# Sixteen-state scan with router and experts: new positions for all side work, and six products by C on VectorE

## The chip, the core and the metric

One core of one Trainium2 chip runs the whole program as one launch. The metric is device time in microseconds, the median of three runs. The engines are named as in the profile: PE is TensorE, PEld its weight loads, DVE VectorE, ACT ScalarE, POOL GpSimd, SP the engine that issues most DMAs.

## What is computed

The input x has 4 sequences of 1024 tokens of 256 numbers. A mamba layer with 512 inner channels and 16 states is followed by a residual and a norm, then by a mixture of 8 experts (two per token), a residual and a norm. Cut to what matters here:

```
xp, res = split(x @ W_in.T)
xc = silu(conv4(xp) + conv_b)
B, C, dt = split(xc @ W_x.T);   dt = softplus(dt * W_dt + b_dt)
for t:                                   # per token, channel e, state n
    h[e, n] = exp(A[n] * dt[e]) * h[e, n] + dt[e] * B[n] * xc[e]
    y[e]    = sum over n of h[e, n] * C[n]  +  D[e] * xc[e]
x = layernorm(x + silu(y + res) @ W_out.T)
x = layernorm(x + experts(x))            # top 2 of 8 by softmax
```

## The kernel before

The tokens are cut into 8 blocks of 512; a sequence is two blocks, so every odd block carries the state of the even one before it. Channels lie on partitions, four groups (c = 0 to 3) of 128. One block is 16 steps, one per state n, and each step has four quarter slots q, one per channel group; (n, q) names a slot. A value such as (17, 1) is slot (1, 1) of the next block. The engines go through the steps in order, each with its own instruction stream:

- **ScalarE** (scale, L967, and decays, L983) makes for step n + 2 the inputs u times B (four activations) and the decays exp(A dt) (one over all four groups). Its side work stands between the scales, at (n, sub): projections and z out of PSUM, the exp and log of softplus, the two silus with their table loads, copies.
- **TensorE** (drive, L641) transposes u B into PSUM bank d_ps, four matmuls a slot, two slots ahead of the scans at most. It then sums states (sum_states, L653): the products h C are transposed and added up in y_ps, in quarters whose slots the table SUM_FINE gives (64 entries, slot number 4 n + q). Gate products (x W_in for res, L669), skip (D xc, L676), in and out projections, router logits and ranks stand at slots of PE_AT (function between, L866).
- **VectorE** scans (L1290): h = decay * h + d_ps, one instruction per slot. Side work at DVE_AT: taps of the convolution (L1301), softplus sums (add_sizes, L1334), step size times input (inputs, L1345), residual and its statistics, the router's pick (L1372), low_size (L1306).
- **GpSimd** multiplies h by the C row (times_c, L1630 to L1644), one instruction per half of the groups, two a step. Besides: the low halves of expert weight pieces at steps of PIECE_STEPS, router arithmetic, and eight row sends a block, each an indirect DMA (send_rows, L1665).
- **SP** loads a C row for step n + 2 when the product that used the ring slot is done (load_c, L534), moves weight pieces, and at the steps of SP_AT loads the residual's input (x_tok), stores B and C of the next block and loads x for the block after.

Beside the scans of block i run the front of block i + 1 (convolution, projections, softplus, transposes), the input projections of i + 2, the back of i - 1 (silu of y, out projection, norm) and the router and placing of i - 2. Each bank of PSUM for this side work (m_ps, two banks, and y_ps before the first block) is handed from use to use in the order of the positions (BANK_OF, bank_counts). The last block has tables of its own (PE_LAST, DVE_LAST, ACT_LAST, POOL_LAST); there is no front left, and there some products by C run on VectorE (DVE_PRODUCTS, product, L1447: half of a state's product, and the slot it stands at). What is left behind the last scan runs in the functions end.

A ring of 5 slots holds h: a scan of state n waits until the sums of state n - 5 are done. Rings of 3 hold inputs, decays and C rows. After the scan stage 71 slots of 128 rows go through the experts, then the last norm. Neither is touched by the change.

Of the kernel before, what the change touches and what calls it, by code (L numbers as in the profile page):

```python
# [49 lines left out]
def setup(nc, d, t):  # L50
    with ExitStack() as ctx:
# [44 lines left out]
        def _(dve):  # L96
# [55 lines left out]
PE_LAST = {'turn0': (0, 0),
           'turn1': (4, 1),
           'logits': (4, 3),
           'ranks': (8, 2),
           'turn_y': ((2, 2), (2, 2), (2, 3), (4, 0)),
           'out0': ((6, 1), (6, 1), (6, 3), (6, 3), (7, 3), (8, 0), (8, 0), (8, 1)),
           'out1': ((9, 3), (9, 3), (10, 1), (10, 1), (10, 3), (10, 3), (11, 0), (11, 0)),
           'gate': ((5, 0), (7, 2), (8, 2), (9, 0), (9, 0), (11, 3), (12, 1), (12, 3)),
           'skip': ((5, 0), (6, 2), (9, 2), (11, 2)),  # L160
           'turn_again': ((14, 0), (14, 1)),
           'logits_again': ((14, 3), (15, 0), (15, 2), (15, 3)),
           'ranks_again': (16, 0)}
DVE_LAST = {'residual': ((8, 2), (11, 0)),
            'variance': (11, 1),
            'pick': (5, 0),
            'rank': (8, 2),
            'sum': (8, 3),
            'invert': (11, 1),
            'place': (13, 2),  # L170
# [5 lines left out]
ACT_LAST = {'yt_copy': (2, 5),  # L176
            'turned': ((1, 1), (3, 1)),
            'silu': (2, 1),
            'exp': (7, 2),
            'normed': (13, 5),  # L180
            'turned_again': ((14, 0), (15, 4)),
            'exp_again': (16, 0)}
# [2256 lines left out]
```

## Time and profile before

| | us |
|---|---|
| median of 3 runs (1405.22 to 1406.02) | 1405.8 |
| the profiled execution, its own time | 1405.61 |
| its span, first to last instruction | 1404.0 |
| scans of blocks 0 to 7 (VectorE's first to last) | 40.5 to 838.6 |
| from the last scan to the last row sent | 838.6 to 883 |
| experts | to 1385 |
| last norm | to 1404 |

Over the whole span TensorE is busy 1280.7 us (91%), VectorE 1100.1 (78%), ScalarE 994.1 (71%), GpSimd 1055.9 (75%). The page's chain of work that ended last covers only the last norm here, 1% of the span, so the scan stage is read from the busy time by stretch, the groups by line, and the timeline. The three costliest groups of the scan stage are GpSimd's products by C (253, 602.5 us), VectorE's scans (512 in two forms, 611 us) and ScalarE's scales (508, 329.9 us) with its decays (127, 253.2 us).

In the views by stretch a busy time is the union of an engine's instructions. For TensorE that includes the pipeline's latency, so the distance of the starts of consecutive instructions is the better measure of a matmul's price.

### The profile page before, as it was taken

The page shows a single profiled execution, that of the slowest core. Times are in us where ns is not written, and L with a number is a line of the kernel's source. Part 1 is how long each engine was busy: PE and PEld are TensorE (multiplying, and loading weights), DVE is VectorE, ACT ScalarE, POOL GpSimd, SP SyncE. Part 2 cuts the span into 40 slices and gives each one's busy share as a digit, 9 for nine tenths or more (in the row PEclk, how much of TensorE's full clock was granted, in tenths as well). Part 3 has the DMA queues.
Part 4 walks back from the last instruction along what each step waited for, and adds up shares of the span by engine and source line. Part 5 has one row for each costly group of instructions (what it writes and reads, how often), then busy time and mean ns, then how long its engine had stood idle before and what let it go on. Part 6 is the DMA issues. An engine that isn't in the chain of part 4 may idle for free. (4 is left out here: it accounts for less than half of the span.)

```text
span 1404.0 us, 28840 instructions
## 1 busy us (share of the span) xinstructions
PE 1280.7 (91%) x8807; PEld 1089.2 (78%) x8808; DVE 1100.1 (78%) x1835; ACT 994.1 (71%) x1364; POOL 1055.9 (75%) x921
## 2 busy tenths in 40 slices
PE   5799899999999999999997995699999999999990
PEld 2477788788778787877886884599999999999980
DVE  6879989899899899899798896666655666566654
ACT  6899999999989999999999864243334333443344
POOL 3488799799989999999999997455555555555545
PEclk9799999999999999999999997799999999999995
DMA  8532132132232232332322337424555723522216
GB/s 280 180 92 80 57 120 81 57 121 84 79 112 88 83 120 74 106 109 81 98 80 88 109 99 271 114 43 116 121 156 148 208 41 66 148 41 41 34 21 247
DMA packets 91017, 150.75 MB, mean 107 GB/s; under 512 B 10892, under 2 KB 43276, under 8 KB 90928
## 3 DMA queue, kind: packets, MB, share of 16 engines
q1 hardware_dynamic: 73216, 121.24, 26.9%
q0 software_dynamic: 16704, 27.29, 9.8%
q10 hardware_dynamic: 1008, 1.07, 0.3%
q8 instruction: 51, 0.84, 0.2%
q14 instruction: 38, 0.31, 0.1%
HBM read 100.79 MB, written 48.78 MB: 107 GB/s over the span
## 5 line engine op out<-in xcount | busy, mean ns | idle before, releaser
L1644 POOL TENSOR_TENSOR arena<-arena 128x1024 f32<-128x1024 f32 x253 | 602.5, 2397 | 7.7 <-DVE arena L1290 1.5
L648 PEld LDWEIGHTS d_ps<-ident,arena 128*128 128x128 f32 x2048 | 242.5, 143 | 150.5 <-issue 67.1
L648 PE MATMUL d_ps<-ident,arena 128*128 128x128 f32 x2048 | 318.8, 279 | 40.2 <-DVE arena L1290 34.0
L967 ACT ACTIVATE arena<-u_tok,b_tok 128x512 f32<-128x512 f32 x508 | 329.9, 713 | 14.0 <-PE d_ps L648 12.0
L1290 DVE TENSOR_TENSOR_SCAN arena<-arena,carry,d_ps 128x512 f32<-128x512 f32 x256 | 312.6, 1263 | 24.7 <-PE d_ps L648 22.1
L1290 DVE TENSOR_TENSOR_SCAN arena<-arena,d_ps 128x512 f32<-128x512 f32 x256 | 298.7, 1205 | 30.9 <-PE d_ps L648 25.7
L2038 ACT ACTIVATE h_t<-ht_ps 128x512 f32<-128x512 f32 x142 | 84.5, 595 | 281.7 <-PE ht_ps L2093 281.7
L661 PE MATMUL y_ps<-ident,arena 128*128 128x128 f32 x2048 | 277.8, 274 | 3.6 <-POOL arena L1644 2.9
L983 ACT ACTIVATE arena<-dt,neg_a 128x2048 f32<-128x2048 f32 x127 | 253.2, 1994 | 0.6 <-DVE arena L1290 0.6
L661 PEld LDWEIGHTS y_ps<-ident,arena 128*128 128x128 f32 x2048 | 235.3, 142 | 5.0 <-POOL arena L1644 4.0
L2078 PE MATMUL h_ps<-arena,xg_t 128*128 x852 | 218.3, 405 | 1.3 <-DVE xg_t L2170 1.3
L2103 PEld LDWEIGHTS y_ps<-arena,h_parts 128*128 128x128 f32 x1704 | 208.4, 188 | 9.6 <-issue 4.1
L2103 PE MATMUL y_ps<-arena,h_parts 128*128 x1704 | 211.3, 280 | 1.8 <-DVE h_parts L2178 1.8
L2178 DVE TENSOR_TENSOR h_parts<-h_t,h_parts 128x512 fp32r<-128x512 f32 x142 | 98.8, 696 | 118.1 <-ACT h_parts L2040 118.1
L2078 PEld LDWEIGHTS h_ps<-arena,xg_t 128*128 128x128 f32 x852 | 156.2, 190 | 34.7 <-issue 1.9
L1997 POOL DMA_INDIRECT expert_out<-y,dest x71 | 128.8, 1814 | 43.8 <-issue 25.5
L1969 POOL DMA_DIRECT2D xg<-expert_rows x71 | 42.1, 593 | 93.6 <-issue 89.7
L1979 POOL TENSOR_TENSOR rest<-b,tags 128x256 f32<-128x256 f32 x71 | 44.7, 629 | 83.2 <-DVE tags L2152 83.2
L2164 DVE TENSOR_TENSOR h<-h_ps,b 128x512 f32<-128x512 f32 x142 | 91.5, 686 | 7.8 <-PE h_ps L2078 1.9
L2040 ACT CAST h_parts<-h_t 128x512 fp32r<-128x512 f32 x142 | 88.1, 620 | 4.5
L2185 DVE SCALAR_TENSOR_TENSOR y<-y_ps,tags,rest 128x256 f32<-128x256 f32 x71 | 34.3, 484 | 58.4 <-PE y_ps L2103 55.3
L2093 PE MATMUL ht_ps<-ident,h 128*128 128x128 f32 x568 | 73.8, 273 | 0.0
(231 smaller groups left out, 1550.5 us busy)
## 6 DMA issues: line engine op xcount, KB each, us to landing
arena<-c_rows SPq DMA_DIRECT2D x128, 256.0 KB, 3.3
arena<-weight_parts SPq DMA_DIRECT2D x20, 1024.0 KB, 5.7
weight_parts<-arena SPq DMA_DIRECT2D x64, 256.0 KB, 3.6
xg<-expert_rows POOLq DMA_DIRECT2D x71, 130.0 KB, 2.4
arena<-in_pieces SPq DMA_DIRECT2D x16, 512.0 KB, 8.7
arena<-in_pieces SPq DMA_DIRECT2D x64, 128.0 KB, 3.4
expert_out<-arena SPq DMA_DIRECT2D x1, 4224.0 KB, 15.3
weight_parts<-arena SPq DMA_DIRECT2D x4, 1024.0 KB, 4.6
```

The costliest lines, as they stand in the source:

```text
L648: last = nc.tensor.matmul(d_ps[:, c % 2, j * P:(j + 1) * P], ub[:, g % U_RING, j, c * P:(c + 1) * P], t.ident[:], start=True, stop=True, i ...
L661: last = nc.tensor.matmul(y_ps[:, j, c * P:(c + 1) * P], h[:, g % H_RING, c, j * P:(j + 1) * P], t.ident[:], start=(n == 0 and c == 0), st ...
L967: nc.scalar.activation(ub[:, g % U_RING, j, :], u_tok[:, j, :], ACT.Identity, scale=b_tok[:, b % 2, j, n:n + 1]).then_inc(scaled, 1)
L983: nc.scalar.activation(decay[:, g % D_RING], dt[:, b % 2], ACT.Exp, scale=t.neg_a[:, n:n + 1])\
L1290: nc.vector.tensor_tensor_scan(h[:, g % H_RING, c, :], decay[:, g % D_RING, c, :], d_ps[:, c % 2, :], 0.0 if i % 2 == 0 else carry[:, n, c ...
L1644: nc.gpsimd.tensor_tensor(h[:, g % H_RING, lo:hi, :], h[:, g % H_RING, lo:hi, :], c_row[:, g % C_RING:g % C_RING + 1, :].broadcast_to([P, ...
L1997: pool.indirect_dma_start(out=d.y, out_offset=bass.IndirectOffsetOnAxis(ap=dest[:, k:k + 1], axis=0), in_=y[:, k, :], in_offset=None, comp ...
L2040: nc.scalar.copy(h_parts[:, 0, lo:hi, :], h_t[:, lo:hi, :]).then_inc(h_high, 1)
L2078: last = nc.tensor.matmul(h_ps[:, g, :].rearrange("p (q n) -> p q n", n=PW), xg_t[:, k % 2, xp, c, :], w_r[:, bass.ds(e % W_RING, 1), q:q ...
L2103: last = nc.tensor.matmul(y_ps2[:, k % 2, 0:DIM], h_parts[:, hp, j, :], w_r[:, bass.ds(e % W_RING, 1), PIECES // 2 + j, wp, :].squeeze(1), ...
L2164: nc.vector.tensor_tensor(h[:, g * HALF:(g + 1) * HALF], h_ps[:, g, :], b1[:, bass.ds(e, 1), g * HALF:(g + 1) * HALF].squeeze(1), ALU.add) ...
L2178: nc.vector.tensor_tensor(h_parts[:, 1, lo:hi, :], h_t[:, lo:hi, :], h_parts[:, 0, lo:hi, :].bitcast(F32), ALU.subtract).then_inc(h_low, 1)
```

## The change

No function changes. The tables get new values: positions of side work on all five engines, the slots of the quarter sums, the steps of the weight pieces (step 3 becomes 2, 4 becomes 3, 6 and 7 become 5 and 6), the last block's positions, the bank of the logits, and the products by C that VectorE does in the last block: (10, 0), (14, 0), (15, 1) before, (0, 1), (4, 0), (10, 0), (13, 0), (15, 0), (15, 1) after.

```diff
-PE_AT = {'turn0': (0, 1),
+PE_AT = {'turn0': (0, 3),
          'turn1': (4, 1),
          'logits': (4, 3),
-         'ranks': (8, 2),
-         'turn_y': ((2, 2), (2, 3), (3, 0), (3, 1)),
-         'out0': ((6, 0), (6, 1), (6, 3), (8, 0), (8, 0), (8, 0), (8, 1), (8, 2)),
-         'out1': ((9, 3), (10, 0), (10, 0), (10, 1), (10, 3), (10, 3), (11, 0), (11, 0)),
+         'ranks': (8, 0),
+         'turn_y': ((2, 3), (2, 3), (3, 1), (3, 1)),
+         'out0': ((6, 1), (6, 1), (7, 1), (7, 1), (7, 2), (8, 0), (8, 1), (8, 1)),
+         'out1': ((10, 0), (10, 0), (10, 1), (10, 2), (10, 3), (10, 3), (11, 1), (11, 1)),
          'ssm': ((3, 0), (3, 2), (3, 3), (4, 0)),
-         'z': (5, 0),
-         'btok': (5, 3),
...
+         'z': (5, 2),
+         'btok': (5, 0),
...
-         'gate': ((5, 0), (5, 1), (5, 2), (5, 3), (6, 0), (7, 2), (8, 3), (9, 0)),
-         'skip': ((9, 2), (11, 0), (12, 3), (15, 3)),
-         'in': (((11, 1), (11, 3)), ((12, 0), (12, 1)), ((15, 0), (15, 0)), ((15, 2), (15, 3)))}
-DVE_AT = {'low_size': (4, 1),
+         'gate': ((4, 3), (6, 0), (6, 0), (8, 3), (5, 3), (9, 1), (9, 0), (10, 0)),
+         'skip': ((8, 2), (11, 3), (12, 3), (15, 3)),
+         'in': (((11, 1), (11, 1)), ((12, 0), (12, 1)), ((14, 3), (15, 0)), ((15, 1), (15, 3)))}
+DVE_AT = {'low_size': (4, 3),
           'inputs': ((10, 1), (11, 2)),
-          'residual': ((8, 2), (11, 0)),
+          'residual': ((8, 1), (11, 1)),
           'variance': (11, 1),
-          'add_sizes': ((9, 0), (9, 1), (10, 1), (11, 0)),
-          'pick': (5, 0),
+          'add_sizes': ((9, 0), (9, 2), (10, 0), (10, 3)),
+          'pick': (4, 3),
...
-          'taps': (((11, 3), (11, 3), (12, 2)), ((13, 3), (14, 3), (15, 0)), ((15, 1), (15, 3), (15, 3)),
-                   ((17, 0), (17, 1), (17, 2)))}
+          'taps': (((11, 3), (12, 1), (12, 2)), ((13, 3), (14, 1), (14, 2)), ((15, 1), (15, 2), (15, 3)),
+                   ((16, 3), (17, 1), (17, 2)))}
 ACT_AT = {'yt_copy': (3, 0),
-          'ssm_out': (3, 0),
...
-          'z_part': ((4, 1), (5, 0), (6, 3), (7, 1)),
-          'size_exp': (7, 5),
+          'ssm_out': (3, 4),
...
+          'z_part': ((4, 5), (5, 1), (5, 3), (6, 3)),
+          'size_exp': (7, 0),
           'size_log': (7, 5),
...
-          'btok': (5, 1),
-          'silu': (1, 5),
-          'exp': (8, 3),
+          'btok': (5, 2),
+          'silu': (2, 1),
+          'exp': (5, 5),
...
-           'weigh': (10, 3),
-           'member': (4, 2),
...
+           'weigh': (11, 2),
+           'member': (5, 0),
...
-           'first_sends': ((12, 1), (14, 0), (14, 2), (15, 1)),
-           'last_sends': ((0, 0), (1, 3), (1, 3), (1, 3))}
-SP_AT = {'x_tok': 6, 'store': 13, 'x_t': 7}
+           'first_sends': ((12, 1), (13, 1), (14, 3), (15, 3)),
+           'last_sends': ((0, 1), (0, 2), (1, 3), (3, 2))}
+SP_AT = {'x_tok': 2, 'store': 11, 'x_t': 8}
...
-DVE_LAST = {'residual': ((8, 2), (11, 0)),
...
-            'pick': (5, 0),
+DVE_LAST = {'residual': ((8, 2), (11, 1)),
...
+            'pick': (4, 3),
...
-             'member': (5, 2),
+             'member': (3, 3),
...
-DVE_PRODUCTS = {(14, 0): (15, 3), (15, 1): (16, 0), (10, 0): (10, 3)}
+DVE_PRODUCTS = {(15, 1): (16, 0), (15, 0): (15, 3), (0, 1): (2, 0), (10, 0): (10, 3), (13, 0): (14, 0), (4, 0): (4, 3)}
...
-SUM_FINE = (18, 18, 19, 19, 21, 21, 21, 22, 22, 23, 25, 26, 27, 28, 28, 29, 30, 31, 33, 34, 35, 35, 36, 37, 41, 42, 43, 43, 44,
-            44, 45, 46, 46, 48, 48, 48, 48, 50, 52, 53, 54, 55, 55, 56, 57, 58, 58, 59, 61, 62, 62, 64, 64, 67, 67, 69, 69, 69,
-            69, 70, 71, 71, 71, 71)
-PIECE_STEPS = (0, 3, 4, 6, 7, 9, 10, 12)
+SUM_FINE = (18, 18, 19, 19, 20, 20, 20, 21, 21, 22, 26, 27, 27, 28, 28, 29, 30, 31, 34, 35, 36, 36, 39, 39, 41, 42, 42, 43, 46,
+            46, 46, 46, 46, 48, 48, 49, 50, 52, 52, 53, 54, 55, 55, 56, 57, 58, 58, 59, 60, 61, 62, 63, 64, 66, 66, 68, 68, 69,
+            70, 70, 71, 71, 72, 72)
+PIECE_STEPS = (0, 2, 3, 5, 6, 9, 10, 12)
...
 BANK_OF = {'turn0': 0,
            'ssm': 0,
            'turn1': 1,
-           'logits': 0,
+           'logits': 1,
```

## Rows read from the trace of the kernel before

**Rows 1.** By block: us, busy PE, PEld, DVE, ACT, POOL (instructions), clock, DMA, GB/s.

```profile
40.50:145.40 104.90, 91.67 (x573) 68.32 (x572) 90.64 (x87) 96.47 (x120) 79.86 (x56) 0.92 0.33 108
145.40:243.70 98.30, 94.19 (x662) 76.44 (x661) 93.16 (x95) 96.17 (x118) 87.27 (x51) 1.00 0.28 88
243.70:342.80 99.10, 96.57 (x693) 79.80 (x692) 92.14 (x117) 95.96 (x120) 86.34 (x71) 1.00 0.27 86
342.80:447.20 104.40, 99.45 (x699) 81.65 (x696) 97.17 (x117) 97.02 (x120) 97.55 (x68) 0.98 0.29 93
447.20:546.20 99.00, 96.47 (x692) 79.67 (x691) 92.01 (x116) 96.10 (x120) 94.82 (x77) 1.00 0.30 96
546.20:647.30 101.10, 97.81 (x699) 80.39 (x697) 95.46 (x116) 97.34 (x121) 97.31 (x68) 1.00 0.31 96
647.30:743.60 96.30, 91.66 (x670) 77.71 (x669) 86.63 (x107) 91.34 (x112) 90.88 (x73) 0.98 0.29 89
743.60:838.60 95.00, 86.53 (x674) 76.08 (x673) 84.12 (x98) 77.98 (x94) 93.04 (x62) 1.00 0.29 91
```

**Rows 2.** Same view, blocks 4 and 5: states 0-2, 3-8, 9-15.

```profile
447.20:462.50 15.30, 13.02 (x108) 11.32 (x107) 15.30 (x17) 15.25 (x16) 14.81 (x11) 1.00 0.23 72
462.50:501.40 38.90, 38.90 (x268) 31.33 (x267) 32.19 (x48) 38.66 (x48) 37.62 (x30) 1.00 0.31 102
501.40:546.20 44.80, 44.55 (x322) 37.02 (x320) 44.52 (x53) 42.19 (x58) 42.39 (x39) 1.00 0.31 99
546.20:562.40 16.20, 13.73 (x112) 11.87 (x110) 16.20 (x17) 16.14 (x19) 15.75 (x10) 1.00 0.21 60
562.40:601.20 38.80, 38.80 (x267) 31.20 (x266) 33.29 (x47) 38.38 (x47) 37.68 (x28) 1.00 0.34 108
601.20:647.30 46.10, 45.29 (x324) 37.33 (x323) 45.97 (x53) 42.82 (x57) 43.88 (x32) 1.00 0.31 99
```

**Rows 3.** Timeline, TensorE, block 4: start, us, line, operation, operands, count.

```profile
490.38 0.60 PE L661 MATMUL y_ps<-ident,arena 128*128 128x128 f32 x4
490.81 1.02 PE L669 MATMUL y_ps<-w_in,x_t 128*128 128x512 f32 x2
491.68 0.60 PE L648 MATMUL d_ps<-ident,arena 128*128 128x128 f32 x4
```

**Rows 4.** Timeline, VectorE and GpSimd around multiplies of L1345, blocks 3 and 4.

```profile
408.27 5.69 POOL L1644 TENSOR_TENSOR arena<-arena 128x1024 f32<-128x1024 f32 x2
408.60 3.14 DVE L1345 TENSOR_TENSOR y_u<-dt,xc 128x1024 f32<-128x1024 f32 x1
...
419.83 1.20 DVE L1345 TENSOR_TENSOR y_u<-dt,xc 128x1024 f32<-128x1024 f32 x1
...
510.77 3.36 POOL L1644 TENSOR_TENSOR arena<-arena 128x1024 f32<-128x1024 f32 x1
```

**Rows 5.** Groups by line, GpSimd, block 7: count, busy us, mean ns, idle.

```profile
L1644 POOL TENSOR_TENSOR arena<-arena 128x1024 f32<-128x1024 f32 x34 | 79.9, 2375 | 0.3
```

**Rows 6.** Timeline, ScalarE, blocks 0 and 3; brackets: idle before, releaser.

```profile
70.13 0.58 ACT L1071 COPY ssm<-m_ps 32x512 f32<-32x512 f32 x1 [2.64 <-PE m_ps L702]
...
379.74 0.21 ACT L1083 COPY b_tok<-m_ps 128x64 f32<-128x64 f32 x1 [1.60 <-PE m_ps L711]
```

**Rows 7.** Groups by line, VectorE and TensorE, block 7.

```profile
L1290 DVE TENSOR_TENSOR_SCAN arena<-arena,carry,d_ps 128x512 f32<-128x512 f32 x64 | 78.1, 1264 | 9.4 <-PE d_ps L648 8.5
...
L661 PE MATMUL y_ps<-ident,arena 128*128 128x128 f32 x264 | 35.9, 273 | 2.7 <-POOL arena L1644 2.5 <-ACT pre L1079 0.2
...
L1451 DVE TENSOR_TENSOR arena<-arena 128x1024 f32<-128x1024 f32 x2 | 3.3, 1663 | 0.0
...
L1355 DVE TENSOR_TENSOR xrow<-m_ps,x_t 128x512 f32<-128x512 f32 x2 | 1.4, 676 | 1.1 <-DMA x_t<-in_x_tok 1.1
```

**Rows 8.** Timeline, VectorE, block 7: the first scan of state 2.

```profile
757.90 2.45 DVE L1290 TENSOR_TENSOR_SCAN arena<-arena,carry,d_ps 128x512 f32<-128x512 f32 x2 [3.52 <-PE d_ps L648]
```

**Rows 9.** Groups by line, GpSimd, from 838.6 to 880 us.

```profile
L1674 POOL DMA_INDIRECT expert_rows<-xrow,pos x16 | 16.2, 1014 | 5.1 <-issue 3.2 <-POOL pos L1663 1.9
```

More of the change, by code:

```diff
@@ L151 @@
-SP_AT = {'x_tok': 6, 'store': 13, 'x_t': 7}
-PE_LAST = {'turn0': (0, 0),
-           'turn1': (4, 1),
-           'logits': (4, 3),
[L155 to L161, printed above, removed]
+POOL_AT = {'halo_fix': (1, 0),
+           'spread': (12, 0),
+           'den': (8, 3),
+           'weigh': (11, 2),
+           'member': (5, 0),
+           'sent': (4, 3),
+           'halo_sums': (1, 2),
+           'rstds': (11, 1),
+           'first_sends': ((12, 1), (13, 1), (14, 3), (15, 3)),
+           'last_sends': ((0, 1), (0, 2), (1, 3), (3, 2))}
@@ new lines @@
+SP_AT = {'x_tok': 2, 'store': 11, 'x_t': 8}
+PE_LAST = {'turn0': (0, 2),
+           'turn1': (1, 1),
+           'logits': (4, 3),
+           'ranks': (8, 1),
+           'turn_y': ((2, 3), (3, 0), (3, 2), (3, 3)),
+           'out0': ((5, 0), (5, 3), (6, 0), (6, 1), (7, 1), (7, 2), (8, 1), (8, 2)),
+           'out1': ((9, 1), (9, 2), (9, 3), (10, 0), (11, 0), (11, 1), (11, 1), (11, 1)),
+           'gate': ((4, 3), (8, 0), (8, 2), (10, 0), (9, 1), (12, 1), (11, 1), (12, 3)),
+           'skip': ((6, 1), (5, 3), (10, 3), (14, 1)),
+           'turn_again': ((13, 2), (14, 1)),
@@ L162 @@
            'logits_again': ((14, 3), (15, 0), (15, 2), (15, 3)),
            'ranks_again': (16, 0)}
-DVE_LAST = {'residual': ((8, 2), (11, 0)),
-            'variance': (11, 1),
-            'pick': (5, 0),
[L167 to L170, printed above, removed]
+DVE_LAST = {'residual': ((8, 2), (11, 1)),
+            'variance': (11, 2),
+            'pick': (4, 3),
+            'rank': (8, 1),
+            'sum': (6, 1),
+            'invert': (12, 0),
+            'place': (15, 0),
@@ L175 @@
             'place_again': (16, 0)}
[L176 to L181, printed above, removed]
+ACT_LAST = {'yt_copy': (3, 2),
+            'turned': ((0, 2), (3, 1)),
+            'silu': (2, 2),
+            'exp': (4, 5),
+            'normed': (13, 0),
+            'turned_again': ((14, 2), (15, 4)),
             'exp_again': (16, 0)}
-POOL_LAST = {'spread': (12, 1),
-             'den': (8, 2),
+POOL_LAST = {'spread': (13, 3),
+             'den': (8, 1),
              'weigh': (12, 0),
-             'member': (5, 2),
-             'sent': (4, 2),
-             'rstds': (11, 3),
-             'last_sends': ((1, 3), (2, 3), (3, 0), (3, 3)),
+             'member': (3, 3),
+             'sent': (7, 2),
+             'rstds': (11, 2),
+             'last_sends': ((0, 1), (3, 1), (5, 0), (6, 2)),
              'sends': ((15, 3), (16, 0), (16, 0), (16, 0), (16, 0), (16, 0), (16, 0), (16, 0)),
```

17 lines of the change are left out of this document (6 added, 11 removed).

## The prediction

> **What bounds the kernel now.** I read the views in this order. First the busy time of the engines by block of the scan: eight blocks of 16 states, cut where VectorE starts a block's first scan [rows 1]. No engine is the bound by itself: in block 4 TensorE, VectorE, ScalarE and GpSimd are busy 96.5, 92.0, 96.1 and 94.8 of 99.0 us, and only in the last block one stands out, GpSimd with 93.0 of 95.0 while ScalarE falls to 78.0. A block average hides a relay, though, so next the same view for thirds of a block [rows 2]. In states 0 to 2 VectorE is full (15.30 of 15.30) and TensorE has 2.3 us over. In states 3 to 8 TensorE is full (38.90 of 38.90) and VectorE has 6.7 us over. In states 9 to 15 both are full (44.55 and 44.52 of 44.80); in the odd block 5, whose scans take a carry, VectorE is the fuller one (45.97 of 46.10). GpSimd, with its 32 products by C, sends, weight pieces and router, works through nearly all of it (37.62 of 38.90 in the middle third). So a move pays only if it takes TensorE work out of states 3 to 8, or VectorE work out of states 9 to 2, and puts it where that engine has time. No move makes ScalarE's 96 us smaller, and a block can hardly be shorter than that.
>
> **The change part by part.** The sum is made against the profiled execution: span 1404.0, its own time 1405.6 us, 0.2 below the median 1405.8. The expert stage and the final norm are not touched and count zero.
>
> TensorE, blocks 1 to 6. The unit comes from the timeline: the four transposes of a quarter of a sum, or of a drive, take 0.44 us (490.38 to 490.81, rounded up), one gate product 0.87 (490.81 to 491.68) [rows 3], and a skip, eight matmuls of the quarter sum's size, 0.87 as well. Counting the positions of old and new tables by thirds: in states 3 to 8, sums go from 22 to 20 quarters, gates from 7 to 5, skips from 0 to 1: -0.87 - 1.75 + 0.87 = -1.75 us. In states 9 to 15, sums 29 to 32, gates 1 to 3, skips 4 to 3: +2.2. In states 0 to 2, sums 13 to 12: -0.44, in time that TensorE has over anyway, so worth nothing. The stretch in which TensorE alone is full thus loses 1.75 us. What states 9 to 15 pay is unknown: counted at 0.44 a unit, TensorE's work there is about 42.7 us before and 44.9 after, against 44.8 (even block) or 46.1 (odd): between nothing and, if the 44.55 busy us leave no room, 1.9. I take +1.05 for an even block, nearer to a full TensorE, and +0.35 for an odd one, where VectorE sets the pace: -0.7 in each of blocks 2, 4, 6, -1.4 in 3 and 5, and -0.7 in block 1, which has no router of an earlier block in states 3 to 8 and so less to relieve: **-5.6**.
>
> VectorE keeps its work in each third; within states 4 and 5 the router's pick now stands where VectorE waits for TensorE. That changes nothing as long as TensorE is full there, and I give it no gain. The taps stay three in states 0 to 2 and nine in 9 to 15.
>
> The two multiplies of step size by input (`inputs`, L1345) read two operands from SBUF, as GpSimd's products do. In block 3 one took 3.14 us and the other 1.20; the long one began 0.3 us after a GpSimd product [rows 4], so it stood until that ended. Beside a multiply of block 4 it was GpSimd's product that took 3.36 us [rows 4] where the mean is 2.4 [rows 5]. Whoever comes second waits. Of the twelve multiplies in blocks 1 to 6 only this one paid 1.9. All GpSimd's side work moves, so the phase is new. With products of 2.4 us running most of the time (79.9 of 95.0 us in block 7 [rows 5]), a random phase would cost 0.8 x 1.2, about 1 us each, 12 in all and 10 more than now. But the first multiply of a block sets the phase in which the second meets GpSimd, and the work between the two stays the same; I take less than a third of it, **+3.0**, between -1.9 (none pays) and +21 (eleven more pay).
>
> ScalarE. The B columns are turned at (5, 0), not (5, 3), and copied half a state later, so the wait of 1.60 us for them in block 3 [rows 6] (and its like in block 6) goes; TensorE is full there, so of 3.2 I count **-1.0**. In block 0, where TensorE's clock is low at first (mean 0.92 [rows 1]), the copy of the projections waited 2.64 us [rows 6]; with four scales put ahead of it most of the wait is filled: **-2.0**, between 0 and -2.6. Exp of the sizes moves half a state ahead of the log, the silu one scale later, one weight piece from state 3 to 2: all of it was busy time and remains that; zero, and up to +0.5 a block if the last log now comes after VectorE wants it in state 9.
>
> SP. The load of x_tok moves from state 6 to 2 and waits for logits, which TensorE still ends in state 4. Behind it on SP wait the C row of state 5 and the weight pieces; SP comes to state 2 only when GpSimd has done state 1, in state 4 or so, and GpSimd takes that row up two states after its load, so it costs nothing; it would, if GpSimd ran less than a state behind the scans. In block 7 residual no longer waits for x_tok (in the next term). The x_t load waits for the last gate, now one state later, and still has a state before the first projection: zero, at most a microsecond a block. Sends of rows keep their number; one no longer stands ahead of the last product of a block. Zero, if sums go on finding products done.
>
> Block 7. Three products more go from GpSimd to VectorE: GpSimd loses 3 x 2.4 = 7.1 us. Two of VectorE's products now took a mean of 1.66 us [rows 7]: +5.0 on 84.1 busy of 95.0. VectorE's idle time there is 9.4 us, 8.5 of it behind TensorE, which itself waited 2.5 us for GpSimd's products [rows 7]. The longest of these waits, 3.5 us ahead of state 2 [rows 8], should go as GpSimd's lag goes, and 1.1 us for x_tok [rows 7] goes; one of the new VectorE products stands in the idle before state 5 and fills all of it. Against that GpSimd's `member` stands at (3, 3), but needs the pick that VectorE makes at (4, 3); GpSimd, which has lost a product and a send ahead of it (2.4 + 1.0 us), gets there first and stands an estimated 3 to 5 us, so much of its gain is spent. VectorE by sum: 95.0 + 5.0 - 3.5 - 1.1 - 1.7 (the product that fills idle time) = 93.7, of which I take **-1.5**, between -5 (GpSimd's lag was all) and +3 (each product takes 3.1 us).
>
> Behind the last scan GpSimd issues 24 sends, of which sixteen took 16.2 us of busy time [rows 9], and is busy nearly throughout. Its last product is now of state 14, so it can begin them some 3 us earlier; the last eight wait for the last rows' router, which goes through other engines: **-1.5**, between -3 and 0.
>
> Sum: -5.6 + 3.0 - 1.0 - 2.0 - 1.5 - 1.5 = -8.6: 1405.6 - 8.6 = **1397.0 us**, with its own bounds 1391 to 1402.
>
> **The rivals.** The first ends slower, by the shared operand path. If the new phase puts the multiplies inside GpSimd's products, each pays 1.9 us in a stretch where VectorE is full. Nine of the twelve paying is 15.2 more than now in place of +3.0, and three products at 3.1 in place of 1.66 add 4.3: 1397.0 + 12.2 + 4.3 = 1413.5. It decides from six additional hits on: (8.6 + 3.0) / 1.9. For it: [rows 4]. Against it: eleven of twelve go through now, and GpSimd is set in phase by each of them. The Trainium skill, "SBUF — State Buffer", section "SBUF: two separate sides", has it as an exclusive lock of VectorE instructions with two SBUF inputs against GpSimd, held for the whole instruction; by that rule it speaks against the three further products as well. The trace agrees: 3.14 against 1.20 us [rows 4].
>
> In the second the relay only shifts. TensorE has the same work in a block, one quarter sum less of it where it has time over; if states 9 to 15 give back all 1.75 us and the multiplies cost +3.0, there remain -1.0 - 2.0 + 1.0 (block 7 and what follows) + 3.0: 1406.6, no change. For it: 44.55 of 44.80 busy [rows 2]. Against it: the odd blocks.
>
> The third gives more than the forecast: GpSimd's and ScalarE's busy time is the floor and the rest falls away. Blocks 1 and 2 at 97.3, 3 to 5 at 98.9 (GpSimd's mean busy time there, 96.6 [rows 1], and an estimated 2.3 us of gaps around its sends), 6 at 95: 586 in place of 598; with -3, -4 and -2 for block 0, block 7 and what follows, -21: 1384.6. Against it: it needs every handshake to be free.
>
> **How the numbers follow.** Forecast 0.48; rival 1 0.17, rival 2 0.20, rival 3 0.15. A measurement here tells about 0.2%, 2.8 us, from no change. Faster takes the forecast and rival 3: 0.63; within 0.2% rival 2 and a little of the forecast's upper edge: 0.21; slower rival 1: 0.16. The range goes half way into rivals 1 and 3: 1387 to 1411.
>
> **What would show it.** By thirds, states 3 to 8 of block 4 near 37 us and 9 to 15 near 46 (rival 2: 39 in sum unchanged, rival 3: 44.8 or less). The multiplies of L1345: at most four above 2.5 us in blocks 1 to 6, else rival 1. No ScalarE wait for the B columns. In block 7, no TensorE wait for GpSimd's products above 1 us, a GpSimd wait of some us ahead of `member`, and five or six VectorE products at 1.5 to 2 us. The prediction is wrong if blocks 1 to 6 together stay at 598 or above, or if a queue stands still behind the early x_tok load.

## The result, and the profile after

The changed kernel takes 1394.7 us (1391.4 to 1398.7, six runs) against 1406.0 (1405.2 to 1410.3) for the kernel before: ratio 0.992, 95% interval 0.991 to 0.994, 11 us faster. Its profiled execution took 1393.69 us, its span is 1392.1, 11.9 less than before.

| profiled execution, us | before | after | difference | predicted |
|---|---|---|---|---|
| start of the scans | 40.5 | 42.5 | +2.0 | 0 |
| block 0 | 104.9 | 101.7 | -3.2 | -2.0 |
| blocks 1 to 6 | 598.2 | 590.1 | -8.1 | -3.6 |
| block 7, to the start of its last scan | 93.7 | 91.0 | -2.7 | -1.5 |
| from there to the first transposes of the experts | 51.9 | 50.1 | -1.8 | -1.5 |
| experts and last norm | 514.7 | 516.7 | +2.0 | 0 |

Busy time by block, the same view as [rows 1]: us, then busy PE, PEld, DVE, ACT, POOL (instructions), granted clock, DMA share, GB/s.

```profile
42.50:144.20 101.70, 91.00 (x572) 68.82 (x571) 89.09 (x88) 96.05 (x120) 80.07 (x56) 0.90 0.31 100
144.20:241.60 97.40, 93.54 (x663) 76.40 (x662) 92.68 (x94) 95.86 (x117) 86.60 (x51) 1.00 0.28 90
241.60:339.50 97.90, 95.27 (x691) 79.71 (x690) 92.06 (x116) 95.72 (x120) 86.41 (x70) 1.00 0.28 87
339.50:440.40 100.90, 97.25 (x700) 80.54 (x698) 96.82 (x116) 96.87 (x120) 97.67 (x69) 1.00 0.29 97
440.40:539.00 98.60, 95.87 (x691) 79.69 (x690) 92.73 (x116) 96.08 (x121) 94.72 (x77) 1.00 0.30 96
539.00:639.70 100.70, 97.29 (x700) 80.58 (x699) 96.62 (x116) 97.19 (x120) 97.48 (x69) 1.00 0.30 97
639.70:734.30 94.60, 90.30 (x674) 76.75 (x673) 87.69 (x108) 91.47 (x113) 90.95 (x74) 1.00 0.30 91
734.30:826.50 92.20, 85.62 (x673) 76.00 (x672) 88.15 (x101) 77.42 (x93) 89.51 (x61) 1.00 0.29 94
```

The engines' busy times hardly moved; what went is waiting. Blocks 4 and 5 gain only 0.4 us each, blocks 3 and 6 gain 3.5 and 1.7, and there the clock column reads 1.00 where [rows 1] has 0.98. The thirds of block 4 (states 0-2, 3-8, 9-15), to be held against [rows 2]:

```profile
440.40:455.80 15.40, 12.69 (x104) 10.97 (x103) 15.40 (x17) 15.35 (x18) 14.69 (x13) 1.00 0.18 62
455.80:493.40 37.60, 37.60 (x266) 31.14 (x267) 32.47 (x50) 37.39 (x46) 36.74 (x28) 1.00 0.38 117
493.40:539.00 45.60, 45.58 (x324) 37.59 (x323) 44.85 (x52) 43.34 (x59) 43.30 (x38) 1.00 0.28 90
```

States 3 to 8 of block 4 fell from 38.90 to 37.60, states 9 to 15 rose from 44.80 to 45.60: the net came out near the count (a gain of 1.75 and a loss of 1.05 were forecast), and most of the gain is paid back.

Where the clock column differed, TensorE's granted clock fell to its lower level, 1.2 GHz (mean 0.50 of full speed from 372 to 374 us and from 676 to 678 us). In the kernel before, state 5 of blocks 3 and 6 against state 5 of blocks 5 and 4 (us, TensorE's busy time, granted clock, DMA share, GB/s):

```profile
371.30:381.20 9.90, 9.90 (x53) 0.83 0.24 81
574.80:582.90 8.10, 8.10 (x53) 1.00 0.20 58
675.10:685.00 9.90, 9.90 (x53) 0.83 0.26 78
475.30:483.20 7.90, 7.90 (x53) 1.00 0.31 87
```

The same 53 instructions took 1.8 and 2.0 us more where the clock stood at 1.2 GHz for a few us. TensorE had had no idle time before either fall (busy 9.40 of the 9.40 us from 362, and 10.20 of the 10.20 us from 665). The changed kernel's profile has no fall between 72 and 840 us. By this reading 3.8 of the 8.1 us of blocks 1 to 6 are these two.

Block 7, groups by line, to be held against [rows 5, 7]:

```profile
L1290 DVE TENSOR_TENSOR_SCAN arena<-arena,carry,d_ps 128x512 f32<-128x512 f32 x64 | 77.5, 1263 | 3.6 <-PE d_ps L648 3.1
L1644 POOL TENSOR_TENSOR arena<-arena 128x1024 f32<-128x1024 f32 x31 | 73.0, 2371 | 0.3
...
L661 PE MATMUL y_ps<-ident,arena 128*128 128x128 f32 x263 | 35.7, 273 | 2.9 <-POOL arena L1644 2.9
...
L1451 DVE TENSOR_TENSOR arena<-arena 128x1024 f32<-128x1024 f32 x5 | 7.6, 1511 | 0.0
```

VectorE's idle time ahead of its scans fell from 9.4 to 3.6 us, five of its products took 1.51 us each, yet TensorE's wait for GpSimd's products did not shrink (2.5 before, 2.9 after).

### The profile page after: what moved, and what is told of

Its sections match the earlier page's. It is cut to its first block and busy times, and to the rows that moved or that the text cites. A ratio compares the mean times of both kernels' runs of the same rounds, so it can differ in the third digit from the quotient of the medians.

```text
span 1392.1 us, 28840 instructions
## 1 busy us (share of the span) xinstructions
PE 1274.4 (92%) x8807; PEld 1089.2 (78%) x8808; DVE 1105.7 (79%) x1838; ACT 992.7 (71%) x1364; POOL 1049.1 (75%) x918
## 5 line engine op out<-in xcount | busy, mean ns | idle before, releaser
L1644 POOL TENSOR_TENSOR arena<-arena 128x1024 f32<-128x1024 f32 x250 | 591.3, 2379 | 7.6 <-DVE arena L1290 1.7
L1290 DVE TENSOR_TENSOR_SCAN arena<-arena,carry,d_ps 128x512 f32<-128x512 f32 x256 | 313.4, 1266 | 12.6 <-PE d_ps L648 9.9
L1969 POOL DMA_DIRECT2D xg<-expert_rows x71 | 42.0, 591 | 93.9 <-issue 90.0
```

The source lines that it names most:

```text
L1290: nc.vector.tensor_tensor_scan(h[:, g % H_RING, c, :], decay[:, g % D_RING, c, :], d_ps[:, c % 2, :], 0.0 if i % 2 == 0 else carry[:, n, c ...
L1644: nc.gpsimd.tensor_tensor(h[:, g % H_RING, lo:hi, :], h[:, g % H_RING, lo:hi, :], c_row[:, g % C_RING:g % C_RING + 1, :].broadcast_to([P, ...
```

## The experiments

Each run's blocks are cut as above, from its profile (us). The ratio is to the kernel before, beside which it was run; 1.000 is no change. A fall is a stretch in which TensorE's granted clock went to half; one costs about 2 us. "Block 7" ends at the start of its last scan; the last column is from there to the first transposes of the experts.

| run | ratio, 95% interval | blocks 1-6 | falls in these | block 7 | then to experts |
|---|---|---|---|---|---|
| before | | 598.2 | 2 | 93.7 | 51.9 |
| changed | 0.992 (0.991 to 0.994) | 590.1 | 0 | 91.0 | 50.1 |
| 1 all but the last block's tables | 0.994 (0.992 to 0.997) | 590.1 | 0 | 94.3 | 51.4 |
| 2 last block's tables only | 1.003 (1.002 to 1.004) | 597.9 | 2 | 97.1 | 50.2 |
| 3 products only | 1.002 (1.001 to 1.003) | 598.0 | 2 | 97.7 | 49.4 |
| 4 changed, three products | 0.995 (0.994 to 0.996) | 590.1 | 0 | 93.0 | 51.4 |
| 5 sums, gates, skips only | 1.023 (1.021 to 1.026) | 624.4 | 1 | 94.2 | 50.7 |
| 6 router and projections only | 1.002 (1.001 to 1.003) | 601.1 | 3 | 93.9 | 51.9 |
| 7 changed, old sums | 1.012 (1.010 to 1.014) | 611.4 | 4 | 96.4 | 50.5 |
| 8 changed, multiplies later | 0.996 (0.994 to 0.998) | 594.6 | 1 | 91.3 | 50.0 |
| 9 changed, old GpSimd and SP | 1.006 (1.004 to 1.008) | 608.4 | 1 | 97.1 | 50.0 |
| 10 TensorE and VectorE only | 1.071 (1.069 to 1.073) | 696.2 | many | 93.2 | 50.4 |
| 11 changed, two more edits | 0.995 (0.993 to 0.996) | 589.3 | 0 | 100.8 | 49.8 |
| 12 sums with partners | 1.011 (1.009 to 1.013) | 610.7 | 0 | 94.2 | 51.5 |

Blocks 1 to 6 repeat within 0.3 us wherever their tables are the same (598.2, 597.9, 598.0; 590.1, 590.1, 590.1), so one profile prices them in these two orders. The other orders have one profile each. In run 9 the profiled execution took 6.3 us more than the median of its ten (1412.7), in run 11 5.3 us more than that of its six (1398.2); their profiles are read with that margin.

**1 to 4: blocks 0 to 6, and the last block.** Run 1 takes all new tables but those of the last block, run 2 those of the last block (all with LAST in their name, and the products), run 3 the products alone; run 4 is the changed kernel with the old products. The slots of the quarter sums, the steps of the weight pieces and SP's steps have no table of their own for the last block: block 7 has the new ones in run 1 and the old ones in runs 2 and 3.

```diff
-DVE_PRODUCTS = {(15, 1): (16, 0), (15, 0): (15, 3), (0, 1): (2, 0), (10, 0): (10, 3), (13, 0): (14, 0), (4, 0): (4, 3)}
+DVE_PRODUCTS = {(14, 0): (15, 3), (15, 1): (16, 0), (10, 0): (10, 3)}
```

> The kernel before with the new positions of blocks 0 to 6 (all steady tables, sum slots, weight pieces, SP steps, bank of the logits); the last block keeps its old tables and its three products. Theory A (the parts add up; the gain of blocks 0 to 6 is a matter of positions): block 0 about 3 us shorter, blocks 1 to 6 together 590 to 594 in place of 598, the start of the scans and the experts as before, so about 7 to 9 us less than the kernel before (1397 to 1399), blocks 1 to 6 without a fall of TensorE's granted clock. Theory B (about 4 of the 8 us by which blocks 1 to 6 fell are the two falls of the clock that the profile of before happens to hold): about 4 us less (1402), and profiles of either kernel show such falls. Theory C (the gain is made in the last block and its products): within 2 us of the kernel before.

> The kernel before with the new tables of the last block and the six products by C on VectorE there; blocks 0 to 6 keep their old positions (the last block still uses the new form of nothing else, so its sums have the old slots). Theory A: block 7 near 92.5 in place of 95.0 us and the tail from the last scan to the experts 1.8 us shorter, together about 4 us less (1402). Theory B (the clock) says the same of this one. Theory C: 8 to 11 us less. The prediction's own step (GpSimd stands 3 to 5 us ahead of member at (3, 3)) is right if such a wait shows in block 7.

> The kernel before with the six products by C on VectorE alone, at the new slots; every other table is the old one. Theory A: GpSimd loses 7 us in block 7, TensorE's waits for products shrink, VectorE has 3 products of 1.2 to 1.8 us more; 1 to 3 us less than before. Rival (VectorE is the bound of block 7 and pays for each product, 1.2 to 1.9 us): 2 to 4 us more than before.

> The changed kernel with the three old products by C on VectorE in place of six; every other table is the new one. Theory A: block 7 2 to 4 us longer than in the changed kernel, with TensorE waiting for GpSimd's products and GpSimd busy to the end; 1397 to 1399. Rival (VectorE pays for the products): 1 to 3 us shorter than the changed kernel, 1392 to 1394.

Run 1 gained 5 to 11 us by its interval: theory A. The two falls of the clock at 370 and 674 us stood in all three profiles with the old blocks (before, runs 2 and 3), and none stood in blocks 1 to 6 of the changed kernel and runs 1 and 4: they are no chance of one profile, but go with that order of work, as far as six profiles show. Other orders have them elsewhere. Run 1 and run 4 share block 0; run 1 took 102.7 us with a fall at 110 us, run 4 100.6 without one, so one fall costs 2.1 us. Both also have one at 744 us in block 7, where the changed kernel's profile has none.

The last block's tables alone, and the products alone, made the old kernel slower (by 2.9 and 1.5 us in the medians, where theory A had 4 and 1 to 3 us less; the rival of run 3 had the direction): block 7 grew by 3.3 and 4.0 us, and the 1.7 and 2.5 us gained behind it did not cover that. In run 3 some 2 us of it is a fall of the clock at 766 us. In the changed kernel the same products are worth 2.0 us in block 7 (93.0 to 91.0), of which one fall is about 2, and 1.3 us behind it.

One thing that the six products need beside them is the new slots of the quarter sums. VectorE's wait ahead of state 2, in run 2 (six products, old sums) and then in the changed kernel:

```profile
756.80 1.28 DVE L1290 TENSOR_TENSOR_SCAN arena<-arena,carry,d_ps 128x512 f32<-128x512 f32 x1 [3.52 <-PE d_ps L648]
...
744.88 1.28 DVE L1290 TENSOR_TENSOR_SCAN arena<-arena,carry,d_ps 128x512 f32<-128x512 f32 x1 [0.85 <-PE d_ps L648]
748.44 1.28 DVE L1290 TENSOR_TENSOR_SCAN arena<-arena,carry,d_ps 128x512 f32<-128x512 f32 x1 [0.53 <-PE d_ps L648]
```

With the old sums it is 3.1 to 3.5 us whatever the products are (before, runs 2, 3, 6 and 7). With the new sums and three products, state 2 still waits 3.3 to 4.5 us in all (runs 1, 4, 5, 10 and 12); with both new, and the last block's tables, 1.2 to 1.9 (changed, runs 8, 9 and 11; waits above 0.4 us counted). So block 7 pays for the products or not by what stands around them.

GpSimd in run 2, block 7, around `member` (start, us, line, operation, operands, [idle before, releaser]):

```profile
773.21 1.74 POOL L1651 TENSOR_TENSOR arena<-arena 128x256 fp32r<-128x256 f32 x1
776.44 0.25 POOL L1718 TENSOR_TENSOR member<-onehot 128x32 f32<-128x32 f32 x1 [1.49 <-DVE onehot L1394]
```

and in the changed kernel:

```profile
766.18 0.74 POOL L1651 TENSOR_TENSOR arena<-arena 128x256 fp32r<-128x256 f32 x1
766.87 0.25 POOL L1718 TENSOR_TENSOR member<-onehot 128x32 f32<-128x32 f32 x1
```

The stall that was predicted exists in run 2, at 1.5 us; in the changed kernel `member` starts without a wait.

**5 to 7: parts of blocks 0 to 6.**

```diff
-         'gate': ((5, 0), (5, 1), (5, 2), (5, 3), (6, 0), (7, 2), (8, 3), (9, 0)),
-         'skip': ((9, 2), (11, 0), (12, 3), (15, 3)),
+         'gate': ((4, 3), (6, 0), (6, 0), (8, 3), (5, 3), (9, 1), (9, 0), (10, 0)),
+         'skip': ((8, 2), (11, 3), (12, 3), (15, 3)),
...
-SUM_FINE = (18, 18, 19, 19, 21, 21, 21, 22, 22, 23, 25, 26, 27, 28, 28, 29, 30, 31, 33, 34, 35, 35, 36, 37, 41, 42, 43, 43, 44,
+SUM_FINE = (18, 18, 19, 19, 20, 20, 20, 21, 21, 22, 26, 27, 27, 28, 28, 29, 30, 31, 34, 35, 36, 36, 39, 39, 41, 42, 42, 43, 46,
...
```

> The kernel before with the new slots of the quarter sums, the gate products and the skips (blocks 0 to 6) and nothing else. Relay theory (the prediction's): states 3 to 8 shorter by 1.3 in an even and 1.7 us in an odd block, states 9 to 15 longer by 0.8 and 1.2, so 0.4 to 0.7 a block; blocks 1 to 6 together 2 to 4 us shorter (594 to 596 in place of 598.0), all of it without the falls of the granted clock at 370 and 674 us if these come from elsewhere. Rival (the sums only shift): blocks 1 to 6 within 1 us of 598. Clock theory (the falls belong to the old sums and gates): both falls go and blocks 3 and 6 are each 2 us shorter besides.

Run 6 moves z, btok, low_size, pick, ssm_out, z_part, ScalarE's btok, member and the logits' bank, and nothing else.

> The kernel before with the new places of the router's pick and members, the projections' outputs (z, its parts, the B columns, the copy of the projections) and the logits' bank, and nothing else. The prediction's step: ScalarE's waits of 1.6 us for the B columns in blocks 3 and 6 go, worth 1 us in all, and the wait of 2.6 us in block 0 goes, worth 2 us (block 0 near 103, blocks 1 to 6 near 597). Rival (moves out of a stretch where TensorE is full change nothing): blocks 0 to 6 as before within 1 us. Clock theory: the falls at 370 and 674 us stay.

Run 7 is the reverse of run 5, on the changed kernel.

> The changed kernel with the old slots of the quarter sums, the gates and the skips; everything else is new. Relay theory: what the sums and gates gave goes back, blocks 1 to 6 together 592.5 to 594.5 in place of 590.1, states 3 to 8 longer and 9 to 15 shorter. Rival (the sums only shift and the rest of the moves made the gain): 590 to 591. Clock theory: falls of the clock come back in blocks 1 to 6, 2 us each.

The sums, gates and skips, which the prediction priced at -5.6, cost 26.2 us in blocks 1 to 6 when they move alone. Taking them back out of the changed kernel costs 21.3, of which four falls of the clock are about 8: the clock theory's half of that run held, the relay's 2 to 4 us did not. In run 6 the falls did not stay, but came at 271, 472 and 575 us; with 2.0 us taken off for each fall it stands at 595.1 and the kernel before at 594.2, so the router's move alone changes nothing (the rival), and block 0 gained 0.5 us of the 2 expected. Length of states in block 4, from scan start to scan start, us (run 6: states 4 to 6 from block 6, as the clock fell in block 4):

| | 4 | 5 | 6 | 9 to 11 | 12 to 15 |
|---|---|---|---|---|---|
| before | 7.8 | 7.9 | 5.3 | 22.1 | 22.7 |
| run 6, router | 8.7 | 7.1 | 5.5 | 22.1 | 22.7 |
| run 5, sums | 8.0 | 6.9 | 7.2 | 26.1 | 22.9 |
| run 12, sums and partners | 8.0 | 6.9 | 5.7 | 22.8 | 26.0 |
| changed | 8.5 | 5.5 | 5.7 | 22.5 | 23.2 |

States 4 and 5 show how parts join. TensorE's busy time in these two states (first drive of state 4 to first drive of state 6) before, in run 6 (block 6), in run 5 and in the changed kernel (block 4); us, TensorE's busy time, granted clock, DMA share, GB/s:

```profile
466.81:482.54 15.73, 15.73 (x110) 1.00 0.27 81
...
670.26:686.07 15.81, 15.79 (x110) 1.00 0.26 84
...
487.24:502.29 15.05, 14.22 (x107) 1.00 0.26 68
...
460.51:474.48 13.97, 13.97 (x107) 1.00 0.37 115
```

Before, TensorE has no idle time there, so the two states last as long as its work, 15.7 us. Run 6 moves VectorE's pick out of state 5 but leaves all gates there: TensorE stays full, nothing is gained, and VectorE waits for it (block 6, state 5):

```profile
682.19 1.22 DVE L1290 TENSOR_TENSOR_SCAN arena<-arena,d_ps 128x512 f32<-128x512 f32 x1 [0.26 <-PE d_ps L648]
684.98 1.22 DVE L1290 TENSOR_TENSOR_SCAN arena<-arena,d_ps 128x512 f32<-128x512 f32 x1 [1.57 <-PE d_ps L648]
686.71 1.22 DVE L1290 TENSOR_TENSOR_SCAN arena<-arena,d_ps 128x512 f32<-128x512 f32 x1 [0.51 <-PE d_ps L648]
```

Run 5 takes two gates (two of 0.87 us) out of the two states but leaves the pick in state 5. There a scan comes late behind the pick, and TensorE stands for it:

```profile
500.39 0.66 PE L648 MATMUL d_ps<-ident,arena 128*128 128x128 f32 x4 [0.83 <-DVE arena L1290]
```

The changed kernel has both moves, TensorE is full again, and the whole of the two gates is gained: 14.0 us. Here the prediction's unit holds, once VectorE's pick is out of the way. What makes run 5 dear lies elsewhere, in state 6 and above all in state 11. TensorE, then VectorE, block 4:

```profile
540.18 2.35 PE L661 MATMUL y_ps<-ident,arena 128*128 128x128 f32 x20
542.36 0.60 PE L648 MATMUL d_ps<-ident,arena 128*128 128x128 f32 x4
542.80 1.06 PE L676 MATMUL y_ps<-diag_d,xc 128*128 128x128 f32 x8
543.69 1.02 PE L689 MATMUL m_ps<-x_t,w_in 128*128 128x512 f32 x2
544.55 0.60 PE L648 MATMUL d_ps<-ident,arena 128*128 128x128 f32 x4
...
547.54 1.53 DVE L1301 SCALAR_TENSOR_TENSOR pre<-m_ps,conv_w,pre 128x511 f32<-128x511 f32 x2 [2.42 <-ACT pre L1015]
```

Five quarter sums and a skip stand ahead of the second half of the input projection at its old place (11, 3), and VectorE's taps, at (11, 3) too, wait 2.42 us for the copy that reads it.

**8: the multiplies of L1345 one slot later.**

```diff
-          'inputs': ((10, 1), (11, 2)),
+          'inputs': ((10, 2), (11, 3)),
```

> The changed kernel with the two multiplies of step size by input one slot later, at (10, 2) and (11, 3); nothing else differs. Theory (whoever comes second on the shared operand path waits, and where VectorE is full each wait is paid): the twelve multiplies of blocks 1 to 6 take another sum than 19.5 us (14.4 would be none hit), the blocks grow or shrink by about as much as their multiplies do, in odd blocks above all. Rival (a wait of VectorE there is filled by TensorE's lead and costs nothing): the multiplies' sum moves by over 2 us and the blocks don't.

The twelve took 19.1 us where they took 19.5, in other blocks, and the blocks moved the way their multiplies did: the theory in direction, though not by the same amount. In block 4 they took 4.55 in place of 3.40 and the block grew by 1.9 us; in blocks 3, 5 and 6 they fell by 1.0 to 1.3 each and the blocks by 0.5 to 0.7. VectorE and GpSimd, block 4:

```profile
504.94 3.35 DVE L1345 TENSOR_TENSOR y_u<-dt,xc 128x1024 f32<-128x1024 f32 x1
508.21 1.21 DVE L1290 TENSOR_TENSOR_SCAN arena<-arena,d_ps 128x512 f32<-128x512 f32 x1
...
504.84 2.37 POOL L1644 TENSOR_TENSOR arena<-arena 128x1024 f32<-128x1024 f32 x1
```

GpSimd began 0.1 us earlier, and the multiply ended 1.1 us after its product, about the time that it takes alone: it stood for all of it. Block 2 grew by 4.1 us, with a 3.37-us multiply and a fall of the clock at 307 us.

**9 and 10: whole engines.** Run 9 is the changed kernel with the old tables of GpSimd, SP and the weight pieces (GpSimd's for blocks 0 to 6; SP's steps and the pieces' reach block 7 too); run 10 is the kernel before with the new tables of TensorE and VectorE and the new sums.

> The changed kernel with the old positions of GpSimd's side work, of SP's loads and of the weight pieces in blocks 0 to 6; everything else is new. The prediction's step: these moves are worth nothing but for the phase of the multiplies of step size by input: blocks 1 to 6 at 590.1 plus or minus half of what the twelve multiplies (19.5 us now) take more or less. Rival (the GpSimd and SP moves belong to the rest as the sums do): a queue or a product that is late costs several us, 594 or more, with waits for GpSimd or for DMA in TensorE's or VectorE's rows.

> The kernel before with all new positions of TensorE (sums, gates, skips, projections, turns, router) and of VectorE in blocks 0 to 6, and the bank of the logits; ScalarE, GpSimd, SP and the last block keep the old ones. Theory (a state takes what the fuller of TensorE and VectorE has in it, so their moves belong together): the sums that cost 26 us alone cost nothing here, blocks 1 to 6 at 590 to 594. Rival (ScalarE's places, which hand the projections on, belong to it as well): 597 or more, with VectorE or TensorE waiting for ScalarE's copies (pre, z_parts, dt).

Both rivals hold. GpSimd's and SP's moves, priced at zero, are worth 18 us in blocks 1 to 6 of this profile with the rest in place (one fall, at 607 us, is 2 of them); by the medians the whole program lost 18 us, so in a usual execution these blocks may have lost less. In its block 7, 6.1 us longer, five VectorE products took 12.6 us in place of 7.6. Run 9, then run 10, block 4:

```profile
501.11 0.69 DVE L1355 TENSOR_TENSOR xrow<-m_ps,x_t 128x512 f32<-128x512 f32 x1 [1.46 <-DMA x_t<-in_x_tok]
...
533.04 0.22 DVE L1422 TENSOR_REDUCE rk<-onehot 128x8 f32<-128x64 f32 x1 [2.03 <-POOL onehot L1742]
```

```profile
551.68 0.19 DVE L1403 TENSOR_REDUCE total<-ex 128x4 f32<-128x32 f32 x1 [12.32 <-ACT ex L1129]
```

VectorE's sum at (7, 2) waits 12.3 us for ScalarE's exp, which the old table has at (8, 3). A reader placed ahead of its writer in slots stops VectorE's whole stream, scans included. That one wait, in blocks 2 to 6, is 61 of the 106 us by which run 10 lies above the changed kernel in blocks 1 to 6, so the run shows that this pair belongs together and leaves open what ScalarE's other places are worth.

**11: two edits to beat the changed kernel.**

```diff
-                            for half, when in enumerate(DVE_AT["inputs"]):
+                            for half, when in enumerate(((10, 2), (11, 3)) if i in (3, 5, 6) else DVE_AT["inputs"]):
...
-             'last_sends': ((0, 1), (3, 1), (5, 0), (6, 2)),
+             'last_sends': ((1, 3), (3, 1), (5, 0), (6, 2)),
```

> The changed kernel with two edits: the two multiplies of step size by input stand at (10, 2) and (11, 3) in blocks 3, 5 and 6 alone, and the first of the last block's late sends stands at (1, 3) in place of (0, 1). Theory: blocks 3, 5 and 6 are 0.7, 0.5 and 0.7 us shorter, as they were with all multiplies moved, while 2 and 4 stay at 97.9 and 98.6; TensorE's wait of 2.03 us for a product at the start of block 7, ahead of which that send stood, falls to about 1.0 and block 7 from 91.0 to 90.0; 1391 to 1393 in all, against 1394.7. Rival: GpSimd has the same work in block 7 and gives the 1.0 us back later (91.0), and the phase of the multiplies differs as the blocks ahead differ, so blocks 1 to 6 stay at 590.

Blocks 3, 5 and 6 gave 0.8, 0.1 and 0.7 us, block 4 lost 0.8, and blocks 1 to 6 ended at 589.3. Block 7 took 100.8 us in this profile: the rival was too mild. TensorE's wait stayed (2.04 us), as the send ahead of that product was another one; the send that had gone stood behind it, and had kept two GpSimd products apart. The changed kernel, where VectorE's product comes in at that send:

```profile
744.46 2.36 POOL L1644 TENSOR_TENSOR arena<-arena 128x1024 f32<-128x1024 f32 x1
746.08 1.83 DVE L1451 TENSOR_TENSOR arena<-arena 128x1024 f32<-128x1024 f32 x1
746.99 1.81 POOL L1674 DMA_INDIRECT expert_rows<-xrow,pos  x1 [0.17 <-issue]
```

Run 11, VectorE's products in block 7, by group, and two of them beside GpSimd:

```profile
L1451 DVE TENSOR_TENSOR arena<-arena 128x1024 f32<-128x1024 f32 x5 | 17.0, 3403 | 0.0
...
744.98 4.66 POOL L1644 TENSOR_TENSOR arena<-arena 128x1024 f32<-128x1024 f32 x2
746.59 4.15 DVE L1451 TENSOR_TENSOR arena<-arena 128x1024 f32<-128x1024 f32 x1
749.61 1.70 POOL L1651 TENSOR_TENSOR arena<-arena 128x256 fp32r<-128x256 f32 x1
...
801.01 2.40 POOL L1644 TENSOR_TENSOR arena<-arena 128x1024 f32<-128x1024 f32 x1
801.20 6.28 DVE L1451 TENSOR_TENSOR arena<-arena 128x1024 f32<-128x1024 f32 x1
803.34 0.76 POOL L1651 TENSOR_TENSOR arena<-arena 128x256 fp32r<-128x256 f32 x1
804.03 2.37 POOL L1644 TENSOR_TENSOR arena<-arena 128x1024 f32<-128x1024 f32 x1
```

17.0 us in place of 7.6 for the same five, 9.4 us more, where block 7 is 9.8 longer; two falls of the clock are in it as well (748 and 809 us), and their share was not separated. The first product shown stood through two GpSimd products and came in ahead of the next instruction, which took 1.70 us in place of 0.73; the second stood through three. Each ended 1.1 us after the last that it stood for. A gap is not always needed, though: in [rows 4] the multiply came in between two products that followed one another (3.14 us, and 5.69 for the pair). What decides was not found. As the median of run 11 lies 5.3 us below this profile and its lowest time is 1393.3, its products can hardly stand this long each time.

**12: the sums with their partners.** Run 5, and with it:

```diff
-         'out0': ((6, 0), (6, 1), (6, 3), (8, 0), (8, 0), (8, 0), (8, 1), (8, 2)),
+         'out0': ((6, 1), (6, 1), (7, 1), (7, 1), (7, 2), (8, 0), (8, 1), (8, 1)),
...
-         'in': (((11, 1), (11, 3)), ((12, 0), (12, 1)), ((15, 0), (15, 0)), ((15, 2), (15, 3)))}
+         'in': (((11, 1), (11, 1)), ((12, 0), (12, 1)), ((14, 3), (15, 0)), ((15, 1), (15, 3)))}
...
-          'xp': ((12, 1), (13, 0), (14, 5), (17, 1)),
+          'xp': ((11, 2), (13, 0), (15, 0), (16, 2)),
```

and the new out1 and taps.

> The kernel before with the new sums, gates and skips, as in the run with these alone (blocks 1 to 6: 624.5), and with them the places that hand TensorE's work on: both halves of the out projection, the input projections, ScalarE's copies of these (xp) and VectorE's taps. Theory (the sums alone cost 26 us because they stood on the out projections in state 6 and pushed the input projections behind the taps that read them in state 11): VectorE's waits in states 5 and 6 (2.1 and 2.3 us in block 4) and 11 (2.4 us) go, blocks 1 to 6 at 597 to 605. Rival (only the whole set of tables fits together, whatever the pair): 612 or more.

Run 12 ended at 610.7, between the theory's band and the rival's: 13.8 of the 26.2 us came back. As the theory says, state 6 fell from 7.2 to 5.7 us and states 9 to 11 from 26.1 to 22.8; but VectorE's wait in state 5, where run 12 leaves the old pick, stayed at 2.09 us, and states 12 to 15 grew by 3.1, with a new wait of 1.27 us for GpSimd's placing, whose tables were the old ones. The pairs named are real; they aren't all.

## Why the prediction was right, and where it was not

The forecast, 1397.0 with -8.6, lies 2.3 us above the result, and the range holds it; no rival came about. That it lies so near is partly luck: two falls of the clock (-3.8), which the sum has not, stand against +2.0 us each in the start and in the experts, and the terms of blocks 0 to 7 were reached by other steps than those named. Point by point:

- **TensorE in blocks 1 to 6 (-5.6, with +3.0 and -1.0: -3.6).** Right as a net of the whole change: 4.3 us of the 8.1 are left when the two falls (3.8) are taken out, and the thirds came out at 37.6 and 45.6 against "near 37" and "near 46". Wrong as a price of the moves that it was ascribed to: "in states 3 to 8, sums go from 22 to 20 quarters" assumes that work within a third is exchangeable. Alone these moves cost 26 us (run 5). Where it was looked at, work could be exchanged within about a state: TensorE leads the scans by two slots at most, so a move pays where TensorE stays without idle time (states 4 and 5) and costs where a scan or a copy then comes late (states 5, 6 and 11 of run 5).
- **VectorE's pick (zero).** Nothing by itself (run 6), but the gates' gain in states 4 and 5 is not whole without it: TensorE stood 0.83 us there in run 5, none in the changed kernel.
- **The falls of the clock** were not in the working at all, though [rows 1] shows 0.98 for blocks 3 and 6. They were worth some 3.8 us. What sets their place stays open: nearly every new order of work had them elsewhere.
- **Multiplies of L1345 (+3.0).** 18.1 to 19.5 us, +1.4, one above 2.5 us: below the forecast, within its bounds. In which block they are hit changes with a shift of one slot (run 8) and with the blocks ahead (run 11).
- **B columns (-1.0).** ScalarE's waits are gone, but the move that removes them is worth nothing alone (run 6).
- **SP and GpSimd side work (zero).** The step that failed most after the first: worth up to 18 us in blocks 1 to 6 by run 9. "It costs nothing" held for the whole set only.
- **Block 0 (-2.0).** -3.2; ScalarE's wait for the projections fell from 2.64 to 0.61 us, but run 6, where it is gone, gained only 0.5 us: the mechanism named is at most a part of it. The prediction left out a multiply of L1345 in this block, 3.12 us before and 1.25 in the changed kernel; what that gave the block was not tested.
- **Block 7 (-1.5).** -2.7. Of its steps three failed: the wait of 3.5 us ahead of state 2 does not go "as GpSimd's lag goes" (3.51 us in run 3, with six products), but only where the sums' slots are new as well; `member` did not stall GpSimd; and TensorE still waited 0.64 and 2.03 us for products at the start of the block. The price of a product on VectorE (1.66) was near (1.51 here), but its upper bound, 3.1, was too low: 4.17 and 3.42 in run 9, 6.28 in run 11.
- **Behind the last scan (-1.5).** -1.8. Runs 2 and 3 against before (-1.7 and -2.5), and the changed kernel against run 4 (-1.3), put it on the products.
- **Start and experts (zero).** +2.0 each. The start is not the change's: runs 1 and 4, with the same tables ahead of the first scan, begin at 40.3 and 40.4. In the experts 1.5 us are TensorE's last 24 matmuls, which took 4.63 us at the lower clock where before they took 3.09.
- **Rival 1** was weighed as a loss of 1.9 us for each multiply; run 8 shows it at 2.1 and 2.2 us (3.35 and 3.37 in place of 1.2), run 11 a product that stood through three GpSimd instructions (6.28). The Trainium skill, "SBUF — State Buffer", section "SBUF: two separate sides", has the port pair as an exclusive lock that whoever starts first holds for the whole instruction; the trace agrees (3.35 us where a product began 0.1 us earlier).

## What to carry to other kernels

In a schedule written by hand, positions on several engines are one object: half of a good move (the sums without the projections, VectorE's sum without ScalarE's exp) can cost several times what the whole gives. Balance the engines over no more than the lead that one has over the next, here about a state, and see for every moved reader that its writer comes ahead of it on the writer's own engine. Where two engines share a path, look at what stands between one engine's long instructions: taking one send of rows from between two products left VectorE standing for both.

## What the runs showed of the hardware

- A VectorE multiply with both operands in SBUF (1.2 us alone) took 3.14 us beside one GpSimd product, 4.15 beside two and 6.28 beside three GpSimd instructions that followed one another, and ended 1.1 us after the last that it stood for. In the first case another product followed without a gap, and the multiply came in ahead of it.
- TensorE's granted clock fell to 1.2 GHz for a few us at the same two places in three kernels that share the order of work in blocks 1 to 6, both times after 9 us without any idle time in the kernel before; each fall cost 1.8 to 2.1 us. Other orders had falls elsewhere, and runs 8 and 9, which move nothing on TensorE, have one each in blocks 1 to 6 where the changed kernel has none.
